# Filled row strips and a new issue order in a float32 causal attention

**Profile.** How to read it: one execution, slowest core, us unless ns; L and a number is a source line. 1 busy time by engine, 2 the same in 40 slices (tenths; PEclk the granted TensorE clock), 3 DMA queues, 4 the chain that set the end, 5 groups by cost and what they waited for, 6 DMA issues and landing times. The chain is left out here.

```text
span 2817.0 us, 25929 instructions
## 1 busy us (share of the span) xinstructions
PE 2583.6 (92%) x9906; PEld 1029.7 (37%) x9907; DVE 940.9 (33%) x2482; ACT 718.5 (26%) x907; POOL 159.2 (6%) x228
## 2 busy tenths in 40 slices
PE   6899999999999999973679999999999999998586
PEld 3334343333333233242443434333423333234364
DVE  6423243324333332220242324323433333222344
ACT  1122212232232223331213221232132232233122
POOL 2000000000000000005300000000000000000433
PEclk9555555555555555556865555555555555555698
DMA  3000000000010000001220010000000000000012
GB/s 101 24 1 23 8 8 8 8 0 8 1 39 1 1 1 1 1 3 58 72 49 1 32 32 9 1 0 1 0 1 1 1 1 1 1 1 1 30 41 78
DMA packets 35215, 45.54 MB, mean 16 GB/s; under 512 B 4560, under 2 KB 25968, under 8 KB 34784
## 3 DMA queue, kind: packets, MB, share of 16 engines
q1 hardware_dynamic: 30784, 35.08, 4.3%
q0 software_dynamic: 4320, 8.92, 0.9%
HBM read 29.56 MB, written 16.82 MB: 16 GB/s over the span
## 5 line engine op out<-in xcount | busy, mean ns | idle before, releaser
L615 PE MATMUL mx<-kt,qt 8*128 8x512 f32 (+3 forms) x2560 | 1152.7, 981 | 32.6 <-PEq L374 23.5
L650 PE MATMUL st<-qt,kt 9*128 9x512 f32 (+3 forms) x2560 | 1020.3, 970 | 4.5 <-ACT probs_at L685 4.4
L685 ACT ACTIVATE probs_at<-st 128x1024 f32<-128x1024 f32 (+3 forms) x640 | 567.4, 897 | 1314.4 <-PE st L650 713.3
L728 DVE TENSOR_REDUCE mxp_at<-mx 128x1 f32<-128x512 f32 x768 | 495.5, 687 | 878.0 <-PE mx L615 871.8
L615 PEld LDWEIGHTS mx<-kt,qt 8*128 8x128 f32 x2560 | 447.5, 309 | 364.6 <-issue 213.7
L650 PEld LDWEIGHTS st<-qt,kt 9*128 9x128 f32 x2560 | 363.0, 307 | 480.8 <-issue 431.2
L666 PE MATMUL av<-probs_at,vs 128*32 128x512 f32 (+3 forms) x2560 | 524.5, 921 | 0.0
L730 DVE CUSTOM_DVE_ANT_0 junk_at<-mx,maskN 128x384 f32<-128x384 f32 (+3 forms) x512 | 234.4, 489 | 585.7 <-PE mx L615 574.5
L934 POOL DMA_INDIRECT perm<-rows,pos x64 | 61.8, 966 | 2511.6 <-DVE pos L917 1248.9
L666 PEld LDWEIGHTS av<-probs_at,vs 128*32 128x32 f32 x2560 | 68.6, 142 | 363.3 <-issue 314.8
L655 PEld LDWEIGHTS st<-maskTb,identb 128*128 128x128 bf16 x512 | 32.7, 108 | 212.0 <-issue 211.5
(11 more groups left out here) (223 smaller groups left out, 978.0 us busy)
## 6 DMA issues: line engine op xcount, KB each, us to landing
w_sb<-in_w_dram SPq DMA_DIRECT2D x16, 256.0 KB, 2.9
perm<-in_pad_dram SPq DMA_DIRECT2D x1, 2600.0 KB, 10.6
rows_f<-perm SPq DMA_DIRECT2D x39, 65.0 KB
rows_f<-perm SPq DMA_DIRECT2D x8, 260.0 KB
q_heads<-qf_pj SPq DMA_DIRECT2D x8, 256.0 KB, 3.3
qt<-q_heads SPq DMA_DIRECT2D x32, 64.0 KB
k_heads<-qf_pj SPq DMA_DIRECT2D x8, 256.0 KB, 5.3
kt<-k_heads SPq DMA_DIRECT2D x32, 64.0 KB
```

The costliest lines, as they stand in the source:

```text
L615: pe.matmul(buf[:, 0:w], QT[row(j, HD), g, (4 * Q + qb) * P:(4 * Q + qb + 1) * P], KT[row(j, HD), g, c * CH:c * CH + w], start=True, stop= ...
L650: mm = pe.matmul(st[half][:, y, off:CH], KT[row(j, HD + 1), g, kb * P:(kb + 1) * P], QT[row(j, HD + 1), g, Q * CH + off:(Q + 1) * CH], sta ...
L685: act.activation(probs[:, s % PB, 2 * half:2 * half + 2, off:CH], st[half][:, :, off:CH], ACT.Exp, scale=SCALE).then_inc(exp_done[half], 1)
L728: ins = v.tensor_reduce(dst, buf[:, 0:w], AX.X, ALU.max)
```

**Starting point.**

| | before |
|---|---|
| median of the runs | 2820.97 us |
| profiled execution, its own time | 2818.89 us |
| its span in the trace | 2817.0 us |
| mean granted TensorE clock | 0.559 of 2.4 GHz |
| PE busy (share of the span) | 2583.6 us (92%) |
| PE weight loads | 1029.7 us (37%) |
| VectorE (DVE) busy | 940.9 us (33%) |
| ScalarE (ACT) busy | 718.5 us (26%) |
| GpSimd (POOL) busy | 159.2 us (6%) |
| HBM traffic over the span | 16 GB/s |

**Computes.**

```python
# 16 heads of 8 elements, t = 2048, all float32
scores = jnp.einsum('bhqd,bhkd->bhqk', q, k) / jnp.sqrt(jnp.float32(8))
scores = jnp.where(causal, scores, -jnp.inf)
attn = jax.nn.softmax(scores, axis=-1)
out = jnp.einsum('bhqk,bhkd->bhqd', attn, v)
```

**Change tried.** The extra row of each strip moves from row 8 to row 31 (`ONE`). QT is first set to zero, as KT is to one. Max tiles now contract rows 0 to 30 of a strip (8 rows of heads and 23 rows of zeros against ones), scores rows 0 to 31 instead of 0 to 8. In the schedule a place (query block, key chunk) is issued as two pairs of max tiles, of heads 0 and 1 or of heads 2 and 3; a pair is started when its first strip, and two of the three banks, are free, and either pair may come first. Units of the first three groups go in the order of chunks 0, 1, 2, 3 instead of 1, 0, 2, 3.

```diff
 NG = H // GH
 RT = P // GH
-ONE = HD
+ONE = RT - 1
 MXBUF = 3
 PB = 3
 
@@ -52,17 +52,13 @@
 W_MOD = 2 + 12 * D
-UNITS = [(g, Q) for Q in (1, 0, 2, 3) for g in range(NG - 1)] + [(NG - 1, Q) for Q in (3, 2, 1, 0)]
+UNITS = [(g, Q) for Q in (0, 1, 2, 3) for g in range(NG - 1)] + [(NG - 1, Q) for Q in (3, 2, 1, 0)]
...
@@ -78,50 +74,57 @@
 def schedule():
 
 
-    maxes = [(u, m) for u, (g, Q) in enumerate(UNITS) for m in max_tiles(g, Q)]
-    last_max = [max(k for k, (x, _) in enumerate(maxes) if x == u) for u in range(NU)]
-    lat = .15
+    places = [(u, qb, c) for u, (g, Q) in enumerate(UNITS) for qb in range(TPC) for c in range(Q + 1)]
+    lat, rate = .15, 1200.
     pe = dve = act = 0.
     rows = [0.] * GH
     free = [0.] * MXBUF
     exp_done, probs_ready = [0., 0.], [None] * NST
-    ready, evacuated = [None] * NU, [None] * NU
+    ready = [None] * NU
     av_free = 0.
     normed = [0] * NC4
-    chores = []
+    chores, halves = [], [0, 1]
     pe_order, act_order, rot = [], [], []
     k = s = half = a = 0
-    while k < len(maxes) or s < NST or a < NST or chores:
+    while k < len(places) or s < NST or a < NST or chores:
         b = len(rot) % MXBUF
         all_rows = max(rows)
         found = []
         if chores:
             t, kind, x = min(chores)
-            found.append((max(pe, t, all_rows, free[b] + lat) - .2, "chore"))
+            found.append((max(pe, t, all_rows, free[b] + lat) - .2, "chore", 0))
         if s < NST and ready[UNIT[s]] is not None and s < a + PB:
-            found.append((max(pe, ready[UNIT[s]] if STEPS[s][2] == 0 else 0., exp_done[half] + lat, rows[2 * half], rows[2 * half + 1]) - .1, "scores"))
+            found.append((max(pe, ready[UNIT[s]] if STEPS[s][2] == 0 else 0., exp_done[half] + lat, rows[2 * half], rows[2 * half + 1]) - .1, "scores", 0))
         if a < NST and probs_ready[a] is not None:
-            found.append((max(pe, probs_ready[a] + lat, all_rows, av_free + lat if STEPS[a][2] == 0 else 0.), "values"))
-        if k < len(maxes):
-            found.append((max(pe, rows[maxes[k][1][2]], free[b] + lat), "max"))
-        t, what = min(found)
+            found.append((max(pe, probs_ready[a] + lat, all_rows, av_free + lat if STEPS[a][2] == 0 else 0.), "values", 0))
+        if k < len(places):
+            for h in halves:
+                found.append((max(pe, rows[2 * h], free[b] + lat, free[(b + 1) % MXBUF] + lat), "max", h))
+        t, what, h = min(found)
         if what == "max":
-            u, x = maxes[k]
-            w = max_width(x)
-            pe = max(t, pe) + .03
-            rows[x[2]] = pe + w / 1200
-            dve = max(dve, rows[x[2]] + lat) + .08 + w * .00104
-            if k == last_max[u]:
-                dve += .25
-                chores.append((dve + .1, "turn", u))
-            free[b] = dve
-            pe_order.append(("rot", len(rot)))
-            rot.append(("max", x))
-            k += 1
+            u, qb, c = places[k]
+            halves.remove(h)
+            pe = max(t, pe)
+            for j in (2 * h, 2 * h + 1):
+                x = UNITS[u] + (j, qb, c)
+                w = max_width(x)
+                pe += .03
+                rows[j] = pe + w / rate
+                dve = max(dve, rows[j] + lat) + .08 + w * .00104
+                free[len(rot) % MXBUF] = dve
+                pe_order.append(("rot", len(rot)))
+                rot.append(("max", x))
+            if not halves:
+                halves = [0, 1]
+                k += 1
+                if k == len(places) or places[k][0] != u:
+                    dve += .25
+                    free[(len(rot) - 1) % MXBUF] = dve
+                    chores.append((dve + .1, "turn", u))
         elif what == "scores":
             off = step_off(s)
             pe = max(t + .1, pe) + .06
-            rows[2 * half] = rows[2 * half + 1] = done = pe + (CH - off) / 1200
+            rows[2 * half] = rows[2 * half + 1] = done = pe + (CH - off) / rate
             if on_diagonal(s):
                 pe = done = max(rows) + .2
                 rows = [done] * GH
...
@@ -232,9 +236,10 @@
 
             @block.gpsimd
             def _(g):
+                g.memset(m.QT[:], 0.).then_inc(pool_set, 1)
                 g.memset(m.KT[:], 1.).then_inc(pool_set, 1)
                 g.memset(m.VS[:], 0.).then_inc(pool_set, 1)
-                g.wait_ge(pool_set, 2)
+                g.wait_ge(pool_set, 3)
                 g.memset(m.VS[:, :, :, HD:HD + 1], 1.).then_inc(pool_set, 1)
 
             @block.vector
...
@@ -609,10 +614,10 @@
                     if kind == "max":
                         g, Q, j, qb, c = x
                         w = max_width(x)
-                        if (qb, c, j) == (0, 0, 0):
+                        if k == OF_UNIT[UNITS.index((g, Q))][0]:
                             for z in range(Q + 1):
                                 pe.wait_ge(heads_in[z], 16 * 2 * GH * (L + 1))
-                        pe.matmul(buf[:, 0:w], QT[row(j, HD), g, (4 * Q + qb) * P:(4 * Q + qb + 1) * P], KT[row(j, HD), g, c * CH:c * CH + w],
+                        pe.matmul(buf[:, 0:w], QT[row(j, ONE), g, (4 * Q + qb) * P:(4 * Q + qb + 1) * P], KT[row(j, ONE), g, c * CH:c * CH + w],
                                   start=True, stop=True, tile_position=(RT * j, 0)).then_inc(mx_ready, 1)
                     elif kind == "turn":
                         pe.wait_ge(max_final, UB + x + 1)
@@ -647,8 +652,8 @@
                         pe.wait_ge(exp_done[half], SB + s)
                     for y in range(2):
                         j = 2 * half + y
-                        mm = pe.matmul(st[half][:, y, off:CH], KT[row(j, HD + 1), g, kb * P:(kb + 1) * P],
-                                       QT[row(j, HD + 1), g, Q * CH + off:(Q + 1) * CH], start=True, stop=True, tile_position=(RT * j, 0),
+                        mm = pe.matmul(st[half][:, y, off:CH], KT[row(j, RT), g, kb * P:(kb + 1) * P],
+                                       QT[row(j, RT), g, Q * CH + off:(Q + 1) * CH], start=True, stop=True, tile_position=(RT * j, 0),
                                        skip_group_check=on_diagonal(s))
                     if on_diagonal(s):
                         for y in range(2):
```

More of the change, by code:

```diff
@@ L59 @@
 FIRST = [UNIT.index(u) for u in range(NU)] + [NST]
-def max_tiles(g, Q):
-    return [(g, Q, j, qb, c) for qb in range(TPC) for c in range(Q + 1) for j in range(GH)]
 def max_width(m):
@@ L137, in schedule @@
             pe = max(t, pe)
-            rows = [pe + (CH - step_off(a)) / 1200 + .05] * GH
+            rows = [pe + (CH - step_off(a)) / rate + .05] * GH
             pe = rows[0] - .05
@@ L177 @@
 TURN_NO = {x: n for n, x in enumerate(x for kind, x in ROT if kind == "turn")}
+OF_UNIT = [[k for k, (kind, x) in enumerate(ROT) if kind == "max" and x[:2] == UNITS[u]] for u in range(NU)]
 class Count:
@@ L379, in _ @@
                 else:
-                    sp.wait_ge(m.sem("pool_set"), 3)
+                    sp.wait_ge(m.sem("pool_set"), 4)
                 def store(n):
@@ L478, in _ @@
                                        scale=m.lngb[:, 0:1]).then_inc(latT_ready, 1)
-                    act.wait_ge(m.sem("pool_set"), 3)
+                    act.wait_ge(m.sem("pool_set"), 4)
                     for c in range(NC4):
@@ L732, in _ @@
                         ins.then_inc(free, 1)
-                        if (qb, c, j) == (TPC - 1, Q, GH - 1):
+                        if k == OF_UNIT[u][-1]:
                             for y in range(MXBUF):
```

**Outcome.** The edit saved 22.7% of the run time.

The changed kernel took 2181.26 us (median of two runs, 2175.26 to 2187.25) against 2820.97 us. The ratio is 0.7732, with a 95% interval of 0.7634 to 0.783: 22.7% less time, 640 us. The profiled execution has a span of 2173.4 us and a mean granted clock of 0.784 (before 0.559).

The account below looks back on a forecast made before the run. TensorE at the low clock was taken to bound attention. 2,817 less 2,305 of attention plus 1,300 at VectorE's pace gives 1,812; some 50 for low-clock stretches makes 1,860 us, range 1,680 to 2,250.

Parts of the forecast that it names:

- the pace of attention: Attention stages: VectorE's reductions and waits for three max buffers set about 1.0 us per max tile, near 1,300 us in all.
- the loss to the low level: Forecast sum: some 50 us added for stretches that stay at the low clock.
- attention is bound by TensorE at the low level: Two attention stages, 2,305 us of the span: TensorE busy for 298.21 of 300 us at granted clock 0.50.
- more rows would lift the level: Maxima and scores: filling strips from 8 and 9 rows to 31 and 32 brings near 2.4 GHz for most of attention.
- The inference: Working array rows raise the clock: 0.84 where 128-row values were said to prevail, 0.70 in the expert stage.
- the rival at 2,600 us: Attention: zeros and ones in the filling don't count as work, only pairing acts; about 2,600 us, no chance of its own.
- the other rival: Attention: clock stays at 0.5 and pairs waiting for two of three buffers block the queue; 2,900 us, chance of slower 0.04.
- some 585 us of imperfect overlap: Attention at the low clock: full sharing by strips would give 1,720 us against 2,305; pairing should win some of that.

**Why the prediction was right in its direction and range, and which terms it had wrong.**

The forecast was 1,860 us, and 2181.26 is 321 us more; it lies inside the range of 1,680 to 2,250 because the range was wide: the pace of attention and the loss to the low level were both put too low.

The main cause of the outcome: the filled strips lift TensorE's granted clock in attention, and the new order gives a quarter of that back. With the filling alone the kernel took 1955.22 us (ratio 0.6934, 0.6922 to 0.6946), 864 us less than the kernel before; with the order alone it took 2911.59 us (ratio 1.0324, 1.0307 to 1.0342), 92 us more than the kernel before; with both, 2181.26 us.

- **That attention is bound by TensorE at the low level, though busy nearly all the time, and that more rows would lift the level: right.** Before, attention ran 2,305 us at a granted clock of 0.51 (1.2 GHz is 0.5); the changed kernel needs 1,657 us at 0.78, and its stretches with scores, maxima and values together are at 1.00, 2.4 GHz (545 to 580 us). 8 and 9 rows per strip stay at 0.552 of mean clock in the new order, 15 and 16 rows at 0.551, 31 and 32 reach 0.784. Filled maxima and filled scores each count: with the scores alone filled the new order took 2397.61 us (one run).

  The inference was better than its evidence. The expert stage of the kernel before (0.70 with 72.08 of 150 us busy) has products over 128 rows, as said; but at 1,200 to 1,220 us, where the values were said to prevail, scores over 9 rows were busy for 12.00 of 20 us, values for 5.47 and masks for 3.75, and TensorE was busy all the time. Only the share of products over all rows is larger there, and no maxima run. The runs bore the idea out all the same.

  Zeros against ones did count here, so the rival at 2,600 us, in which they don't, didn't occur. Its price was wrong too: where the clock did stay low, with the new order and unfilled strips, the kernel took 2911.59 us, near the 2,900 us of the other rival, in which pairs wait for buffers.

  The Trainium skill, in "TensorE: Matmul & The Clock Gate", Part 1, says that "the default state is throttled, and activity releases the throttle" and ties the level to how busy the engine has been. This trace agrees on two levels, 0.50 and 1.00. Busy time alone, as the profile counts it, doesn't explain it: the kernel before was busy for 298.21 of 300 us at 0.50, and what made the difference here was the rows in use and, with full rows, the strips in use.
- **That nearly all of attention would then run at the high level, with about 50 us lost: wrong, and the largest miss.** The mean of 0.78 over 1,657 us means that about 1,657 x (1 - 0.78) x 2 = 730 us stayed at 0.5. By windows of 2 us in the first layer, nearly half of this lies where the order issues long runs of maxima alone, a pair on two of four strips at a time (22 tiles in 19.14 us at the end of one unit), and most of the rest right behind such runs: scores there still took 1.22 us for two instructions that take 0.70 us at the high level. What this cost is an estimate from the kernel with copies told below: at 0.98 its attention took about 716 us per layer, 1,432 us in all, so some 225 us of the 1,657 went to the low level, against the 50 forecast.
- **That pairing would win some of 585 us of imperfect overlap: wrong in sign.** I counted what full sharing would save, and not what pairs do to the maxima between the units. Without filling the new order cost 92 us at nearly the same level (0.552 of mean clock, before 0.559), with it 226 us. The weight loads of the unfilled maxima waited for VectorE for 213.2 us instead of 140.0; whether that is the 92 us wasn't tested.
- **VectorE and three banks as the pace, 1.0 us per max tile and 1,300 us of attention: too fast.** In the runs of maxima alone a tile took 0.87 us (22 in 19.14 us) to 0.95 us (VectorE's bursts of three begin 2.85 us apart), but the whole is 1,657 / 1,280 = 1.29 us per tile; with the filling alone it is 1,429 us of attention, 1.12 us per tile. For that kernel the estimate was 129 us low, and for the changed order with copies, at 0.98, about 132 us.

Why the order costs: span times mean clock is 1,706 us with the filling alone and 1,704 us with both, as if no more of TensorE's full-speed time was used and more of it came at half speed. The test is a kernel that does more: when, in runs of six or more maxima, the two idle strips computed copies of maxima that nobody reads, the clock in attention rose from 0.78 to 0.98 and the time fell from 2181.26 to 1952.66 us (ratio to the kernel before 0.6938, 0.6892 to 0.6983). In a run of maxima VectorE then was busy for 17.18 of 20 us instead of 13.77, and the same 22 tiles took 14.97 us instead of 19.07. The level isn't all: at 0.98 the new order with copies took the time that the old order took at 0.91 to 0.92 (716 and 717 us in the first layer's attention), so the new order costs something at the high level as well, and VectorE, nearly full in the runs, is the likely bound. The old order of units instead of the new left 2173.01 us. Letting a pair start with one free bank instead of two left 2196.05 and 2228.09 us, so my first explanation, that this condition makes the maxima pile up, fell as an account of the time.

Long runs lower the clock in the old order too. With the filling alone 29 tiles took 25.23 us from 270 us on, with a clock of 0.50 at 280 to 290 us, and at the start of a layer, with 34 max tiles ahead of the first turn, it was at 0.50 from 90 to 135 us; from 500 to 800 us, where a unit ends with some 10 tiles alone, it stayed at 1.00. The orders differ in how much they have of this: by the instruction order that each program works out, 104 of a layer's 640 max tiles stand in runs of 16 or more in the old one, 238 in the new. This count isn't the whole account. With one free bank per pair it is 100, and yet the time was that of the changed kernel, with the clock at 0.50 also where scores, masks and values went between pairs (528 to 550 us). Which property of the pairs lowers it there isn't settled.

The Trainium skill, in "TensorEngine Tiling (Array Packing)", Key Properties, says that different tiles can load weights and multiply in parallel. The trace agrees: copies and maxima on different strips start 0.01 us apart (440.58 and 440.59 us), so the copies could run without delaying the maxima.

**What to carry to other kernels.**

Where TensorE is busy all the time at a granted clock of 0.5, ask how much of the array its products use; products with a few rows may be filled to whole strips, here with zeros against ones, and their matmuls take no longer at the same level (the longest of the maxima 1218 ns before and with the filling alone). Then look for stretches at 0.5 in small windows, because a mean of 0.78 is two levels and not one, and judge an issue order also by how long it leaves strips idle, not only by how well it overlaps. A fast check whether such a stretch costs through the clock is useless work on the idle strips: if the time falls, it does.

**What the runs showed of the hardware.**

- Half-filled strips (15 and 16 rows) gave the time of unfilled ones, 2913.08 (one run) against 2911.59 us; full strips gave 2181.26. It wasn't proportional.
- Added matmuls can make a kernel faster: 1,032 more instructions, 229 us less.
- Filled maxima alone on two strips ran at 0.50 (500 to 520 us of the changed kernel), with TensorE busy for 20.00 of 20 us; with copies on the other two such a run was at 1.00.
- The loss outlasts its cause: in the changed kernel the clock was 0.50 from 500 to 540 us, but the maxima alone ended at about 525 us.
